# Expert casts set further apart, and shared matrices cast straight into SBUF in column pieces

### Which function is being tuned?

```python
# layer 0, x is [2, 8192, 1024] f32
x = x + layernorm(retention(layernorm(x)))      # 16 heads, wq wk wv wg wo, decay per head
x = x + layernorm(ffn(layernorm(x)))

def ffn(x):                                     # xf: all tokens x 1024
    weights, idx = gate(xf)                     # 2 of 16 experts
    h = silu(xf @ We1 + be1) * (xf @ We3 + be3) # per expert, 512 wide
    y = combine(h @ We2 + be2)
    z = silu(xf @ ws1 + bs1) * (xf @ ws3 + bs3) @ ws2 + bs2   # shared, 1024 wide, all tokens
    return y + z
```

### Which lines change?

Expert casts 0 to 7 are issued under every fifth prefix tile from tile 8 on, 8 to 15 under every second own tile from 0 to 14. The DRAM scratch `wsbf` is gone. GpSimd issues casts of ws1 and ws3 straight into SBUF under own tile 15, in four pieces of 256 columns each, and ws2 in one piece one step later. TensorE waits for the pair of pieces that it is about to read.

```diff
--- before.py
+++ after.py
@@ -29,7 +29,6 @@
 SBUF_END = 229376
 WNAMES = ("wq", "wk", "wv", "wg", "wo")
 XR = 6
-OWN_CASTS, SHARED_CASTS = (0, 2, 4, 6, 8, 10), (1, 5, 9)
 YR = 6
 BIG = 1.0e30
 LANES = 4
@@ -91,7 +90,6 @@
     out_t = nc.dram_tensor("out", [TCORE, D], F32, kind="ExternalOutput").ap()
     x2d = nc.dram_tensor("x2d", [TCORE, D], BF16, kind="Internal").ap()
     wxbf = nc.dram_tensor("wxbf", [E * 128, WROW], BF16, kind="Internal").ap()
-    wsbf = nc.dram_tensor("wsbf", [128, 24, D], BF16, kind="Internal").ap()
     ysc = nc.dram_tensor("ysc", [2 * TCORE, D], F32, kind="Internal").ap()
     xscr = nc.dram_tensor("xscr", [TCORE, D], F32, kind="Internal").ap()
 
@@ -296,8 +294,8 @@
         s_bn3, s_var3, s_nmr3, s_x2 = sem("ln3_bn"), sem("ln3_var"), sem("ln3_nmr"), sem("x2_tm")
         s_gl, s_gmx, s_gexp, s_comb = sem("gate_logits"), sem("gate_max"), sem("gate_exp"), sem("comb_ready")
         s_ct, s_cev = sem("comb_tr"), sem("combine_ready")
-        s_xc, s_sc_ws, s_x2d = sem("expert_cast"), sem("shared_cast"), sem("x2_stored")
-        s_ws = tuple(sem(f"ws{i}") for i in (1, 3, 2))
+        s_xc, s_x2d = sem("expert_cast"), sem("x2_stored")
+        s_ws13, s_ws2 = tuple(sem(f"ws13_{i}") for i in range(4)), sem("ws2")
         s_su1, s_su3, s_sus, s_suev = sem("su_h1"), sem("su_h3"), sem("su_silu"), sem("su_ready")
         s_cho, s_rank, s_inv = sem("chosen_ready"), sem("rank_mm"), sem("invert_mm")
         s_hot, s_wix, s_tok = sem("hot_ready"), sem("widx_ready"), sem("tok_ready")
@@ -351,14 +349,6 @@
                 sp.dma_start(out=xtile[:, i % XR, :], in_=src).then_inc(s_x[i % XR], 16)
             for t in range(NT):
                 b = (NPT + t) % XR
-                if t == NT - 2:
-                    sp.wait_ge(s_sc_ws, 48)
-                    sp.wait_ge(s_oq, 2 * NT)
-                    sp.dma_start(out=ws1[:, :, :], in_=wsbf[:, 0:8, :]).then_inc(s_ws[0], 16)
-                    sp.wait_ge(s_ok, 2 * NT)
-                    sp.dma_start(out=ws3[:, :, :], in_=wsbf[:, 8:16, :]).then_inc(s_ws[1], 16)
-                    sp.wait_ge(s_ov, 2 * NT)
-                    sp.dma_start(out=ws2[:, :, :], in_=wsbf[:, 16:24, :]).then_inc(s_ws[2], 16)
                 sp.wait_ge(s_x2, t + 1)
                 sp.dma_start(out=x2d_t[:, t, :], in_=x2_bf[:, :]).then_inc(s_x2d, 16)
                 sp.dma_start(out=xscr_t[:, t, :], in_=xtile[:, b, :]).then_inc(s_spill[b], 16)
@@ -427,8 +417,8 @@
             pool.dma_start(out=be2_sb[0:E + 1, :], in_=be2[:, :]).then_inc(s_castb, 16)
             for i in range(3, NPT + 2):
                 ln1(i)
-                if i % 4 == 1 and i < 45:
-                    expert_cast((i - 5) // 4)
+                if i % 5 == 3 and 3 < i < 45:
+                    expert_cast((i - 8) // 5)
             pool.wait_ge(s_const, 16 * 20)
             for t in range(NT + 1):
                 if t + 2 < NT:
@@ -442,11 +432,18 @@
                     if t > 2:
                         pool.wait_ge(s_x2, t - 2)
                     rsqrt(6 + (t - 1) % 2, s_nmr3)
-                if t in OWN_CASTS:
-                    expert_cast(10 + OWN_CASTS.index(t))
-                elif t in SHARED_CASTS:
-                    c = 8 * SHARED_CASTS.index(t)
-                    pool.dma_start(out=wsbf[:, c:c + 8, :], in_=wshr[:, c:c + 8, :]).then_inc(s_sc_ws, 16)
+                if t < NT and t % 2 == 0:
+                    expert_cast(8 + t // 2)
+                if t == NT - 1:
+                    pool.wait_ge(s_oq, 2 * NT)
+                    pool.wait_ge(s_ok, 2 * NT)
+                    for c in range(4):
+                        cs = slice(c * 256, (c + 1) * 256)
+                        pool.dma_start(out=ws1[:, :, cs], in_=wshr[:, 0:8, cs]).then_inc(s_ws13[c], 16)
+                        pool.dma_start(out=ws3[:, :, cs], in_=wshr[:, 8:16, cs]).then_inc(s_ws13[c], 16)
+                if t == NT:
+                    pool.wait_ge(s_ov, 2 * NT)
+                    pool.dma_start(out=ws2[:, :, :], in_=wshr[:, 16:24, :]).then_inc(s_ws2, 16)
                 if t < NT:
                     pool.wait_ge(s_oge, 2 * t + 2)
                     if t > 0:
@@ -673,6 +670,8 @@
 
             def shared_up(c):
                 blk, o = divmod(c, 8)
+                if c < 8 and c % 2 == 0:
+                    pe.wait_ge(s_ws13[c // 2], 32)
                 if c >= 2:
                     pe.wait_ge(s_suev, c - 1)
                 for w, bank, done in ((ws1, SUP[c % 2][0], s_su1), (ws3, SUP[c % 2][1], s_su3)):
@@ -681,8 +680,6 @@
                                          start=(ch == 0), stop=(ch == 7))
                     last.then_inc(done, 1)
 
-            pe.wait_ge(s_ws[0], 16)
-            pe.wait_ge(s_ws[1], 16)
             pe.wait_ge(s_tbe, tuse["x", NT - 2])
             shared_up(0)
             pe.wait_ge(s_ap, 2 * NT)
@@ -770,7 +767,7 @@
                 h_T(j)
             down(NRT - 1)
 
-            pe.wait_ge(s_ws[2], 16)
+            pe.wait_ge(s_ws2, 16)
             pe.wait_ge(s_castb, 16)
             for t in range(NT):
                 for hf in range(2):
```

### Where does the old version spend its time?

One profiled execution on the slowest core, in us unless ns is written; L12 is line 12 of the kernel. 1 busy time (PEld: TensorE's weight loads), 2 busy tenths in 40 slices (PEclk: granted clock), 3 DMA queues, 4 the chain that ended last, 5 costly groups with the idle time before them and its releaser, 6 DMA issues.

```text
span 1492.2 us, 23216 instructions; the slowest of 8 cores (1464.5 to 1492.2 us)
## 1 busy us (share of the span) xinstructions
PE 1265.7 (85%) x7907; PEld 633.7 (42%) x7907; DVE 851.7 (57%) x1348; ACT 409.8 (27%) x468; POOL 322.5 (22%) x531
## 2 busy tenths in 40 slices
PE   0676998987999899997999989899789988999773
PEld 0333554543455455454445444444334444444221
DVE  0554886774888878886878756622212222222687
ACT  0211222222222144343334433122223222222111
POOL 0211111111111121222121110012334433442222
PEclk9988999999999999998999989999999999999997
DMA  9997999999992456895992150075876378553996
GB/s 188 206 172 146 158 140 160 137 159 134 166 148 86 85 107 141 118 129 137 138 146 78 44 191 22 1 275 192 247 251 244 119 231 308 185 210 111 281 322 242
DMA packets 48496, 244.57 MB, mean 164 GB/s; under 512 B 13743, under 2 KB 14127, under 8 KB 42496
## 3 DMA queue, kind: packets, MB, share of 16 engines
q0 software_dynamic: 21520, 153.19, 51.7%
q1 hardware_dynamic: 24560, 81.52, 17.6%
q10 hardware_dynamic: 2304, 8.39, 1.4%
HBM read 366.85 MB, written 102.76 MB: 315 GB/s over the span
## 4 chain that ended last, share of the span: by engine, by line
PE 49%; DMA 25%; DVE 9%; SPq 6%; issue 5%; another core or an unknown queue 2%; POOL 1%; ACT 1%; DVEq 0%; POOLq 0%; ACTq 0%
PE pS L519 12%; DMA xtile<-x_pre 9%; DMA wring<-wxbf,widx 9%; PE pA L519 5%; PE pB L519 5%; DMA xscr<-xtile 5%; PE pS L736 4%; PE pT L514 3%; PE pS L680 3%; DMA yb<-ysc 2%; PE pA L736 2%; PE pO L519 2%; PE pB L736 2%; PE pKT L519 2%
## 5 line engine op out<-in xcount | busy, mean ns | idle before, releaser
L400 POOL TENSOR_SCALAR ve<-mv 128x1 f32<-128x1 f32 x112 | 36.5, 326 | 778.5 <-DVE mv L923 769.0
L519 PE MATMUL pS<-wvT,xlnfm 128*128 128x512 bf16 x848 | 199.6, 390 | 0.0
L519 PEld LDWEIGHTS pS<-wvT,xlnfm 128*128 128x128 bf16 x848 | 83.0, 100 | 93.5 <-issue 10.4
L920 DVE BATCH_NORM_STATS2 bnb<-xtile 128x6 f32<-128x512 f32 x80 | 55.1, 688 | 103.3 <-DMA xtile<-x_pre 58.9
L519 PE MATMUL pA<-wkT,xlnfm 128*128 128x512 bf16 x424 | 101.8, 384 | 1.4 <-ACT xlnfm L802 1.4
L519 PE MATMUL pB<-wkT,xlnfm 128*128 128x512 bf16 x424 | 100.9, 381 | 0.0
L736 PE MATMUL pS<-wring,XgT 128*128 128x512 bf16 x384 | 96.1, 396 | 0.0
L491 POOL DMA_INDIRECT ysc<-Yb,ydst x48 | 48.1, 1002 | 195.3 <-DVE Yb L1204 187.9
L795 ACT ACTIVATE xln_bf<-xtile,nmr,rstd 128x1024 bf16<-128x1024 f32 x64 | 78.7, 1231 | 42.2 <-POOL nmr L405 42.2
L1211 DVE TENSOR_TENSOR htm<-pB,h 128x512 bf16<-128x512 f32 x24 | 16.6, 691 | 105.5 <-PE pB L736 97.5
L462 POOL DMA_INDIRECT wring<-wxbf,widx x48 | 48.7, 1015 | 124.4 <-DVE tokx L1196 73.1
(11 more groups left out here) (326 smaller groups left out, 2425.8 us busy)
## 6 DMA issues: line engine op xcount, KB each, us to landing
wxbf<-wexp POOLq DMA_DIRECT2D x16, 3072.0 KB, 32.4
xtile<-x_pre SPq DMA_DIRECT2D x48, 512.0 KB, 30.1
xtile<-x_own SPq DMA_DIRECT2D x16, 512.0 KB, 4.4
xscr<-xtile SPq DMA_DIRECT2D x16, 512.0 KB, 5.3
uring<-xscr SPq DMA_DIRECT2D x16, 512.0 KB, 23.2
ya<-ysc SPq DMA_DIRECT2D x16, 512.0 KB, 21.0
yb<-ysc SPq DMA_DIRECT2D x16, 512.0 KB, 24.6
out<-obuf ACTq DMA_DIRECT2D x16, 512.0 KB, 8.4
```

Of the source, the lines that this page charges most:

```text
L519: last = pe.matmul(bank, xf[:, ch * 128:(ch + 1) * 128], wT[wname][:, ch, hf * 512:(hf + 1) * 512], start=(ch == 0), stop=(ch == 7))
L920: dve.bn_stats(bnb[:, slot, 0:6], halves[0])
```

### How fast was the old version?

| what | before |
|---|---|
| median of 3 runs | 1509.08 us (1496.6 to 1516.4) |
| profiled execution, its own time | 1494.06 us |
| its span (slowest of 8 cores; the cores 1464.5 to 1492.2) | 1492.2 us |
| busy: PE, DVE, ACT, POOL | 85%, 57%, 27%, 22% |
| DMA traffic of the core | 244.57 MB, mean 164 GB/s |
| share of 16 DMA engines: GpSimd's queue, SyncE's queue | 51.7%, 17.6% |
| chain that ended last: PE, DMA, DVE | 49%, 25%, 9% |
| of it, loads of x_pre | 9% |
| idle time of VectorE before its first step on a tile, ended by loads of x_pre | 58.9 us |

### What was predicted before the run?

The prediction took TensorE, with gaps, to bound the kernel where the change acts. It summed 1509 - 18 (prefix) - 5 (own tiles) + 15 (late pieces) = 1501 us, and predicted 1499 us, range 1474 to 1522 us.

### Did it help?

Change in run time: -2.9%.

The changed kernel takes 1460.04 us where the kernel before takes 1503.42 us in the same rounds: a ratio of 0.971, 95% interval 0.9635 to 0.9786, so 2.9% faster. It was forecast at 1499 us and within 2%. Measured a second time, beside other kernels, it gave 0.9669 (0.9614 to 0.9723).

What follows compares the result with a forecast made beforehand.

Steps and rivals of the forecast that it cites:

- I give back 18 of the 33 us that TensorE idles there: Prefix, 120 to 490 us: casts every five tiles instead of four were to save 18 us of TensorE's 33 us idle.
- the crowd of first loads: Start of the prefix: the crowding of first loads was to remain, with no gain counted for it.
- 6 free microseconds behind each cast: Prefix: a 32.4 us cast every five tiles (39 us) was to leave some 6 us free behind it.
- The sum began at 1509 us: Whole kernel: the starting time from which the gains were subtracted and the cost added, giving 1501 us.
- The 7.7 us for a prefix tile: Prefix: time per tile, taken as 370/48, used to set the interval between casts (31 or 39 us).
- 5 us of gain forecast: Own tiles, 580 to 700 us: eight casts, one every two tiles, were to save about 5 of 12 us idle.
- 15 us of cost forecast for late pieces: End of own tiles: pieces queue behind tile 14's cast, last pair about 20 us late, 5 into existing idle; 15 us charged.
- The strongest way to the other side: Shared pieces cast at half speed, 24 us a pair, last 65 late: near 1550 us; slower by over 2% had 0.07.
- The forecast's other end: Loads get all that casts leave free, pieces land in time: about 1470 us; faster by over 2% had 0.15.

### Why was the prediction wrong?

**The main cause: room behind each cast in the prefix, so that the x loads land in time.** On core 5, between 140 and 440 us, a cast of one expert took 34.9 us, median, in the kernel before (first line) and 31.9 us in the changed one (second):

```profile
DMA to landing us min/median/max: 31.6/34.9/36.3
```

```profile
DMA to landing us min/median/max: 30.9/31.9/32.2
```

An undisturbed prefix tile takes 7.8 us. With a cast every four tiles (31 us) the casts ran back to back; three times the next was issued 3 to 5 us before the last had landed, and after each of these TensorE stopped, for 4.5, 3.8 and 12.9 us. The x loads of that stretch took up to 53.9 us, six buffers could not cover that, and TensorE stood still and then ran at a lowered clock. Time to landing of these loads, and TensorE's wait, in the kernel before:

```profile
DMA to landing us min/median/max: 7.1/28.7/53.9
```

```profile
PE pO L533 <- DVE v_pre L942: 22.3, 4, 12.9
```

With a cast every five tiles (39 us) from tile 8 on, 7 to 8 us were free behind each cast, the longest such load took 27.9 us and TensorE waited 0.9 us in all. The last matmul of the prefix began 40 us earlier on the median core (438.9 for 479.1 us), which is nearly all of the gain: 1503.42 to 1460.04 us, a ratio of 0.971. Going back to every four tiles, with number and start of the casts as changed, the prefix ended 28 us later (ratio 0.9894); going back to a first cast at tile 5, with the wide spacing, 13 us later, all lost before 140 us (ratio 0.979). The two add up to about the 40.

**Where the prediction failed: "I give back 18 of the 33 us that TensorE idles there; the crowd of first loads stays."** The cause was named rightly, and the term was mis-sized: 18 us forecast for the prefix, 40 measured. Three things were left out.
- The arithmetic gave 6 free microseconds behind each cast, without a reason why they should repair only about half of the waits. They repaired all: from 140 us on the change left 0.9 us of that wait on each of the eight cores, where there had been 15.5 to 25.2. With the first cast put back to tile 5 and the wide spacing kept, too, all lateness was gone by 140 us: where the casts leave room the backlog is worked off, it does not linger.
- The crowd at the start (x loads beside those of weights and tables) did not stay as it was. The kernel before issued its first cast at 77.7 us, the changed one at 115.9. That was worth 13 us, and that the cast moves could be read from the diff (tile 5 became tile 8).
- The stops cost more than their idle time. Over the eight cores the wait in the prefix fell from 41 to 9 us, median, that is by 32 us, but the prefix by 40. Most of the rest is TensorE working slowly behind a stop: on core 5 it was busy 336.8 us for 2023 matmuls from 120 us to just past the prefix's end, and after the change 329.0 us for 2017. After the stop of 4.5 us at 234 us, 16 matmuls took 5.33 us in place of 3.45.

Smaller slips stood beside this. The sum began at 1509 us, where the kernel before took 1503.42 in the rounds compared, and 1501 became 1499 without a reason. The 7.7 us for a prefix tile came from dividing a stretch of 370 us by all 48 tiles, though these took from about 60 to 485 us; that it is close to the undisturbed 7.8 is luck.

The Trainium skill ("DMA: Bandwidth & Descriptors", section "Issuing engines are not separate DMA queues") says that DMAs started by different engines run on the same 16 DMA engines and interleave. The trace agrees: SyncE's x loads, which share no queue with GpSimd's casts, took 28.7 us, median, with the casts back to back and 14.3 with room between them.

**The own tiles: 5 us of gain forecast, 1 measured.** The gain came and was eaten at once. TensorE's waits for the tile held up by late stores went from 3.0 to 10.2 us over the cores to 1.3 to 1.5. But GpSimd issues in program order, and under own tile 15 it now issues eight pieces, 0.9 us each, before it scales the gate of that tile. The chain of waits at that place, in the kernel after (GpSimd issues until 834, then the last piece is under way):

```profile
827.67 1.01 POOL ws L442
828.68 0.89 POOL ws L443
...
833.88 41.54 DMA ws<-wshr
875.42 0.24 issue
875.66 5.30 PE pS L679 x16
```

TensorE's waits around it:

```profile
PE pT L511 <- DVE m_tm L1045: 8.7, 1, 8.7
...
PE pS L679 <- DMA ws<-wshr: 2.0, 1, 2.0
```

The wait for m_tm, which needs the scaled gate, was 1.1 us before; on all eight cores it is now 8.7 to 8.9 us. These 7.6 us more are a wait that the prediction did not have.

**The end of the own tiles: 15 us of cost forecast for late pieces, 2.0 us of wait measured.** The sequence was right: the pieces queue behind the cast of tile 14, which was issued at 803.6 us and landed at 835.1. But that is 12 us before TensorE began the shared matmuls, where the forecast had the two together (888 and 890 us), and the four pairs then landed at 846.7, 855.9, 864.5 and 875.4 us, some 10 us apart and not 12. TensorE, held up by the gate, began the shared matmuls at 847.2 us, half a microsecond behind the first pair, and came too early only for the last pair, by 2.0 us. The gate's wait hides late pieces: 7.6 us earlier TensorE would have met a first pair that had not landed, so the two do not add up, and by these times (no run tried it) removing the gate's delay would have given little of the 7.6 us back. With the 3.4 us by which the shared matmuls took longer, this end cost 11 us on that core. That this is near the 15 is luck: most of it is the gate.

**The strongest way to the other side, pieces with short rows at half the speed, did not come.** The pieces write rows of 512 bytes; 4 MB landed in 875.4 - 835.1 = 40.3 us, or 10.1 us for a pair, where the 2 MB casts with long rows had taken 23.9 us, 12 for the same bytes. The Trainium skill ("DMA: Bandwidth & Descriptors", section "Specifications") names 512 bytes as the least transfer for full rate; these pieces, just at that size, agree. The forecast's other end, that the loads get all that the casts leave free and the pieces land in time, about 1470 us, is nearest to what came, and 1460 us lies beyond it; faster by over 2% had been given a chance of only 0.15.

**What the direct pieces are for.** Alone they change nothing that was measurable: with the expert casts of before, the kernel with the pieces stood at a ratio of 0.9998 (0.9959 to 1.0037). With the expert casts moved, the detour by the DRAM scratch costs: with it kept, the own tiles took 418.4 us, and with its three casts put back as mere traffic under own tiles 1, 5 and 9 they took 412.8 us for 404.3, and the kernel 1472.54 us for 1463.77. So the pieces pay for the two casts that moved from the prefix into the own tiles; the own tiles took 405.1 us before the change and 404.2 after.

Left open: the routed part took 6.6 us longer on core 5 after the change, though nothing in it changed. On the median core it is 5 us (355.5 and 360.8), while the other kernels, with the same routed part, had 356.4 to 362.6; no run took that up. Nor was it tried to issue the pieces after the gate.

### What carries over to other kernels?

Compare the time of a background transfer with the interval at which it is issued. Here, where the two were about equal (35 us against 31), the foreground loads fell behind until the buffers ran out, and 7 to 8 us of room behind each transfer took away all the waits, not a share of them. When costing such a wait, look at each end of it: how many tiles the buffers cover, and how long the matmuls behind each stop stay slow. Work issued by an engine that also does small steps on the path (here the gate behind eight pieces) delays those steps by its issue time.

### What did the hardware show that was not expected?

- Issuing a cast DMA of a 512 KB column piece held GpSimd for 0.9 us; a cast of a whole 3 MB expert, with far longer rows, held it for 0.6 us.
- From 140 to 440 us a cast of one expert took 34.9 us, median, back to back and 31.9 us with room behind it, a tenth less, while the loads beside the casts went from 28.7 to 14.3 us, half: in this contention it was the small loads that lost.
